# A two-layer decoder on one core: four softmax attentions in head pairs with feature-major outputs, and a gate stage of its own

## What was changed

`split_attention` becomes `long_attention` (xat0, rec1) and `short_attention` (att1, win1). The values get 32 columns of ones beside each head's 32 columns, so that a matmul gives the output and, 32 times over, its sums; 224 queries stream at once; two heads fill partitions 0 to 63 and 64 to 127 of one bank. ScalarE copies the pair out, GpSimd sorts values and sums into feature-major tiles, and VectorE takes the reciprocal and multiplies once for four heads. No result is turned. In the short form, maximum, exponential and row copies act on two heads at once, the score bank is single, and the 20 filler matmuls of each step are gone. The projections behind the attentions load features on partitions; the bias joins the residual on GpSimd, and `out2` gives its result feature-major (`chain`). `out3` becomes `gate_stage`: gate with features on partitions, blend, turn, norm, and the query's rotary partner by a permutation matmul in place of a second projection.

```diff
-                for t in chunks[c]:
-                    for a in range(NA):
-                        ins = nc.tensor.matmul(O[64 * a:64 * a + V1, 0:TP], V[u][:, t, h, :], PT[n % 2][:, t, a * TP:(a + 1) * TP],
-                                               start=(t == 0), stop=(t == nt - 1))
-                nc.tensor.transpose(Oq[:TP, 0:128], OT[n % 2][:, :], ident[:, :]).then_inc(o_done.sem, 1)
+                for t in quarter[j]:
+                    for i in range(2):
+                        ins = nc.tensor.matmul(O[64 * i:64 * i + 64, 0:T], V[u][:, t, 2 * (n % 2) + i, :], PT[n % 2][i][:, t, :],
+                                               start=(t == 0), stop=(t == nt - 1), skip_group_check=True)
...
+            def sort_out(it, n, made=None):
...
+                for i in range(2):
+                    h = 2 * (n % 2) + i
...
+                    nc.gpsimd.tensor_copy(val[w][32 * h:32 * h + 32, :], W[n % 2][64 * i:64 * i + 32, :]).then_inc(sorted_out.sem, 1)
...
+                    nc.gpsimd.tensor_copy(tot[w][32 * h:32 * h + 32, :], W[n % 2][64 * i + 32:64 * i + 64, :]).then_inc(sorted_out.sem, 1)
...
+            def body(it, first, last):
+                have = ok(first, last)
+                for n in pairs(last):
+                    for j in range(4):
+                        if have(n + 1):
+                            scores(it, n + 1, j)
+                        if j == 1 and have(n):
+                            rows_of_max(it, n, 1)
+                        if j == 3 and have(n + 1):
+                            rows_of_max(it, n + 1, 0)
+                        if have(n):
+                            scores_T(it, n, j)
+                        if have(n - 1):
+                            values(it, n - 1, j)
...
+                nc.scalar.activation(W[n % 2][:, :], O[:, 0:T], ACT.Copy).then_inc(o_out.sem, 1)
...
+                nc.vector.reciprocal(inv[:, cols], tot[G % GB][:, cols]).then_inc(inv_done.sem, 1)
...
+                nc.vector.tensor_tensor(o_sb[w][:, :], val[w][:, :], inv[:, :], ALU.mult).then_inc(norm_done.sem, 1)
...
+def short_attention(nc, stage, q, k, v, out, consts, mask=None):
...
+                nc.vector.tensor_reduce(nmax[w][:, :, :], S[:, :, 0:NA * T].rearrange("p i (a c) -> p i a c", a=NA), X, ALU.max,
+                                        negate=True).then_inc(max_done.sem, 1)
...
+                nc.scalar.activation(PT[n % 2][:, :, :, :].rearrange("p i t q -> p i (t q)"), ST[n % 2][:, :, 0:nt * T], ACT.Exp).then_inc(exp_done.sem, 1)
...
+def gate_stage(nc, stage, o1T, recT, wg, bg, res, y_out, wq, bq, swap, trig, q_out, consts):
...
+                    for k in range(2 * C):
+                        src = oT[w] if k < C else rec[w][0]
+                        ins = nc.tensor.matmul(lin[c % 2][:, 0:T], wg_sb[:, k, c * 128:(c + 1) * 128], src[:, k % C, :],
+                                               start=(k == 0), stop=(k == 2 * C - 1))
...
+                        ins = nc.tensor.transpose(tp[a][:TP, c * 128:(c + 1) * 128], dT[:, c, a * TP:(a + 1) * TP], ident[:, :])
...
+                    nc.tensor.matmul(per[c % 2][:, 0:T], swap_sb[:, :], qf[:, c, :], start=True, stop=True).then_inc(per_done.sem, 1)
...
-        lambda: token_stage(nc, "out1", B, T, TP, T, a, zs=[grouped(ctx1)], wz=a["xo0"], bz=a["xbo0"], res=rows(x1),
-                            norm=True, y_out=rows(x2), tm=[(a["wg0"], None, NE, router(lg0))]),
+        lambda: token_stage(nc, "out1", B, T, TP, T, a, zs=[cols_of(ctx1)], wz=a["xo0"], bz=a["xbo0"], res=rows(x1),
+                            norm=True, turned=True, y_out=rows(x2), tm=[(a["wg0"], None, NE, router(lg0))]),
```

More of the change, by code:

```diff
@@ L186, in token_stage @@
         wz_sb = r.sb("wz", [128, C * nz, D]) if nz else None
-        bz_sb = r.sb("bz", [tk, D]) if nz else None
-        res_sb = r.sb("res", [tk, nt, D]) if res is not None else None
+        bz_sb = (r.sb("bz", [128, C]) if chain else r.sb("bz", [tk, D])) if nz else None
+        res_sb = [r.sb(f"res{w}", [tk, nt, D]) for w in range(2)] if res is not None else None
         y = r.sb("y", [tk, nt, D]) if xT is None else None
@@ L192, in token_stage @@
         std, rstd, eps = r.sb("std", [tk, nt]), r.sb("rstd", [tk, nt]), r.sb("eps", [128, 1])
-        yT = [r.sb(f"yT{w}", [128, C, n]) for w in range(2)] if xT is not None else [r.sb("yT", [128, C, n])] * 2
+        yT = [r.sb(f"yT{w}", [128, C, n]) for w in range(2)] if xT is not None or chain else [r.sb("yT", [128, C, n])] * 2
         fm_o = [[r.sb(f"fo{w}{i}", [128, C, n]) for i in range(len(fm))] for w in range(2)]
@@ L315, in _, with add_bias @@
                         pool.memset(tm_o[w][i][:, :, :], 1.0).then_inc(const_set, 1)
-            for e in (y_free, fm_free, tm_free):
+            for e in (y_free, fm_free, tm_free, res_ready):
                 pool.sem_inc(e.sem, e.items * e.k)
-            def step(it, s, front, back):
-                if front and y_out is not None:
+            if res is not None:
+                pool.wait_ge(w_loaded, 16 * len(fixed))
+            def add_bias(it, s):
+                w = s % 2
+                pool.wait_ge(res_loaded[w].sem, res_loaded[w].at(it, s // 2))
+                pool.nop(nofuse=True)
+                for i in range(nt):
+                    nc.gpsimd.tensor_tensor(res_sb[w][:, i, :], res_sb[w][:, i, :], bz_sb[:, :], ALU.add).then_inc(res_ready.sem, 1)
+            def step(it, s, front, back):
+                if front and res is not None:
+                    add_bias(it, s + 1)
+                if front and chain:
+                    pool.wait_ge(F.dve_out.sem, F.dve_out.at(it, s + 1))
+                    pool.nop(nofuse=True)
+                    pool.dma_start(y_out(it * 2 + s + 1), yT[(s + 1) % 2][:, :, :]).then_inc(y_stored.sem, 16)
+                elif front and y_out is not None:
                     pool.wait_ge(y_ready.sem, y_ready.at(it, s + 1))
@@ L369, in job @@
                 if kind == "tpz":
-                    e, k = (mean_ready, i + 1) if gate and w == 1 else (z_loaded, z_loaded.k)
+                    e, k = z_loaded, z_loaded.k
                     pe.wait_ge(e.sem, e.at(it, s, k))
@@ L415, in step @@
                     job(it, s + 1, F, m)
-                for m in range(n_tpy) if back else []:
+                for m in range(n_tpy) if back and not turned else []:
                     job(it, s, K, m)
@@ L419, in step @@
                     job(it, s + 1, F, m)
+                for m in range(n_tpy) if back and turned else []:
+                    job(it, s, K, m)
                 for m in range(n_tpy, K.NJ) if back else []:
@@ L481, in _ @@
             run(act, step)
-        per = nt * (4 * gate + (res is not None) + norm) + norm
+        per = nt * norm + norm
         @block.vector
         def _(dve):
-            for e in (F.dve_out, K.dve_out, y_ready, var_ready, mean_ready, rope_ready, part_dve):
+            for e in (F.dve_out, K.dve_out, y_ready, var_ready, rope_ready, part_dve, t_out):
                 dve.sem_inc(e.sem, 2 * max(1, e.k))
@@ L518, in make_y @@
[L518 to L530, removed]
@@ new lines, in make_y @@
+                dve.wait_ge(std_ready.sem, std_ready.at(it, s))
+                own.done(nc.vector.reciprocal(rstd[:, :], std[:, :]))
+                dve.wait_ge(dve_step, own.last())
+                if y_out is not None:
+                    dve.wait_ge(y_free.sem, y_free.at(it, s - 1))
+                if n_tpy:
+                    dve.wait_ge(K.mm_done.sem, K.mm_done.at(it, s - 1, n_tpy))
+                for a in range(nt):
+                    nc.vector.tensor_scalar(y[:, a, :], t[:, a, :], mv[:, a, 0:1], rstd[:, a:a + 1],
+                                            ALU.subtract, ALU.mult).then_inc(y_ready.sem, 1)
@@ L1212, in _, with long_attention @@
             body(B - 1, False, True)
-def split_attention(nc, stage, npast, nk, kt, q, k, v, out, consts, shared=False, mask=None):
+def long_attention(nc, stage, npast, nk, kt, q, k, v, out, consts, shared=False):
     nt = nk // kt
[L1228 to L1233, removed]
+    ncb = nk // 2
+    halves = [list(range(0, 4)), list(range(4, nt))]
+    quarter = [halves[0][:2], halves[0][2:], halves[1][:len(halves[1]) // 2], halves[1][len(halves[1]) // 2:]]
+    GB = 2
+    NP = 2 * GB
     steps = npast * B * HG // GB
-    V1 = HD + 1
-    AHEAD = 2 if NC == 1 else 1
-    SA = 1 if NC == 1 else NA
     with ExitStack() as ctx:
         r = Room(nc, ctx, stage)
+        ident = r.sb("ident", [128, 128])
         identb = r.sb("identb", [128, 128], BF16)
@@ new lines, in _, with make_v @@
+                pool.memset(V[u][:, :, :, HD:64], 1.0).then_inc(ones_set, 1)
+                pool.wait_ge(ones_set, 2 * u + 2)
+            for e in (sorted_out, out_free, v_made):
+                pool.sem_inc(e.sem, e.items * e.k)
+            def make_v(it, G, pair=None):
+                u = G % GB
+                if pair is not None:
```

(217 more changed lines are left out.)

865 lines of the change are left out of this document (580 added, 285 removed).

## What the kernel has to compute

```python
# x: 8 sequences x 224 tokens x 512 features, 16 heads of 32; context 750 tokens; 2 past states of 1024 tokens
x = LN(x + self_attention_with_relative_positions(x))             # layer 0, not touched
x = LN(x + attention(q=x, k=ctx, v=ctx) @ Wo + bo)                # 750 keys           stages xat0, out1
x = LN(x + moe_ffn(x))                                            # top 2 of 8 experts, not touched
a = softmax(q k^T / sqrt(32)) v @ Wo + bo                         # 224 keys           stages att1, out2
r = mean over p in (0, 1) of softmax(rq rk_p^T / sqrt(32)) rv_p   # 2 x 1024 keys      stages pkv1, rec1
g = sigmoid(concat([a, r]) @ Wg + bg)
x = LN(x + a * (1 - g) + r * g)                                   #                    stage  out3
x = LN(x + windowed_attention(rope(x Wq), rope(ctx Wk)) @ Wo + bo)  # 65 keys of 224   stages wkv1, win1, out4
x = LN(x + moe_ffn(x))                                            # not touched
```

## Where the time went without the edit

| Engine | busy us | share of the span |
|---|---|---|
| TensorE matmul (PE) | 5618.2 | 85% |
| TensorE weight load (PEld) | 4088.3 | 62% |
| VectorE (DVE) | 2729.8 | 41% |
| ScalarE (ACT) | 2174.8 | 33% |
| GpSimd (POOL) | 853.2 | 13% |

### Profiler output for the unedited kernel

One profiled execution on the slowest core, in us unless ns is written; L12 is line 12 of the kernel. 1 busy time (PEld: TensorE's weight loads), 2 busy tenths in 40 slices (PEclk: granted clock), 3 DMA queues, 4 the chain that ended last, 5 costly groups with the idle time before them and its releaser, 6 DMA issues. The chain is left out here.

```text
span 6600.8 us, 123252 instructions
## 1 busy us (share of the span) xinstructions
PE 5618.2 (85%) x40156; PEld 4088.3 (62%) x40156; DVE 2729.8 (41%) x6989; ACT 2174.8 (33%) x5028; POOL 853.2 (13%) x1208
## 2 busy tenths in 40 slices
PE   9799654998489999949988799999996888965995
PEld 7566343665267777737554477777774666734774
DVE  1355443665311111134553466666663534530003
ACT  0355232554111111102652255555552214611110
POOL 1443132000210000012101100000000011002001
PEclk9899777999799999979999899999998999977998
DMA  3999365554222222133532565665653234423344
GB/s 106 238 266 235 106 197 132 123 123 107 56 102 93 90 72 97 58 123 95 129 101 95 127 136 131 138 135 132 139 125 92 75 93 102 95 79 117 145 145 147
DMA packets 760625, 808.11 MB, mean 122 GB/s; under 512 B 296876, under 2 KB 572593, under 8 KB 752273
## 3 DMA queue, kind: packets, MB, share of 16 engines
q1 hardware_dynamic: 679872, 611.40, 35.5%
q0 software_dynamic: 68832, 173.59, 9.2%
q10 hardware_dynamic: 11760, 21.11, 0.9%
HBM read 589.98 MB, written 215.65 MB: 122 GB/s over the span
## 5 line engine op out<-in xcount | busy, mean ns | idle before, releaser
L1530 DVE TENSOR_REDUCE rec_nmax<-rec_S 112x1 f32<-112x1024 f32 x512 | 627.0, 1225 | 361.0 <-PE rec_S L1365 361.0
L1853 PE MATMUL exp_ring<-exp_hT,exp_w 128*128 128x280 f32 x3072 | 731.8, 400 | 12.7 <-DVE exp_hT L1914 7.9
L1838 PE MATMUL exp_ring<-exp_xT,exp_w 128*128 128x280 f32 x3072 | 730.5, 400 | 4.5 <-DVE exp_o L1930 3.4
L1853 PEld LDWEIGHTS exp_ring<-exp_hT,exp_w 128*128 128x128 f32 x3072 | 581.2, 190 | 158.2 <-DVE exp_hT L1914 9.9
L1838 PEld LDWEIGHTS exp_ring<-exp_xT,exp_w 128*128 128x128 f32 x3072 | 584.0, 191 | 146.9 <-issue 4.5
L1472 ACT ACTIVATE rec_PT<-rec_ST 128x896 f32<-128x896 f32 x512 | 469.9, 918 | 404.3 <-PE rec_ST L1393 404.2
L1406 PE MATMUL rec_O<-rec_PT,rec_V 128*33 128x112 f32 x8192 | 493.0, 262 | 0.0
L1406 PEld LDWEIGHTS rec_O<-rec_PT,rec_V 128*33 128x33 f32 x8192 | 369.8, 111 | 126.6 <-issue 100.0
L1390 PE MATMUL rec_ST<-rec_Q,rec_K 96*128 96x224 bf16 x2048 | 439.0, 261 | 0.5 <-ACT rec_Q L1479 0.5
L1393 PE MATMUL rec_ST<-rec_Q,rec_K 98*128 98x224 bf16 x2048 | 436.5, 260 | 0.0
L381 PE MATMUL out_front<-out_wz,out_zT 128*112 128x512 f32 x768 | 372.9, 644 | 24.4 <-DMA out_fw<-in_xq 19.4
(11 more groups left out here) (342 smaller groups left out, 9617.1 us busy)
## 6 DMA issues: line engine op xcount, KB each, us to landing
exp_w<-in_w SPq DMA_DIRECT2D x64, 1024.0 KB, 8.9
rec_K<-scr_pk_h SPq DMA_DIRECT2D x192, 256.0 KB, 4.6
rec_V<-scr_pv SPq DMA_DIRECT2D x64, 528.0 KB
exp_w<-in_fc SPq DMA_DIRECT2D x32, 1024.0 KB, 8.6
exp_w<-in_pj SPq DMA_DIRECT2D x32, 1024.0 KB, 12.9
rec_K<-scr_pk_m SPq DMA_DIRECT2D x128, 256.0 KB, 5.1
xat_K<-scr_ck_h SPq DMA_DIRECT2D x96, 187.5 KB, 3.9
out_z<-scr_ctx SPq DMA_DIRECT2D x80, 224.0 KB, 5.2
```

The source lines that it names most:

```text
L1530: nc.vector.tensor_reduce(nmax[n % 2][:, turn:turn + 1], S[0][:, :, 0:ncb], mybir.AxisListType.XY, ALU.max, negate=True).then_inc(max_done ...
L1838: ins = nc.tensor.matmul(bank[:, :hc], w1s[:, c, f * 128:(f + 1) * 128], xT[:, c, s * hc:(s + 1) * hc], start=(c == 0), stop=(c == C - 1))
L1853: ins = nc.tensor.matmul(bank[:, :hc], w2s[:, f, c * 128:(c + 1) * 128], hT[:, f, s * hc:(s + 1) * hc], start=(f == 0), stop=(f == FC - 1))
```

## Measured

The kernel now needs 2.5% more time.

The changed kernel takes 6782.15 us (median of five runs, 6750.41 to 6790.78) against 6613.47: the ratio of its runs to those of before is 1.0248, with a 95% interval of 1.0233 to 1.0264. It is slower by 2.5%, where 7.3% faster was forecast. The profiled execution took 6750.41 us; its mean granted TensorE clock is 0.900 (0.925 before).

A forecast was written before the change was run, and what follows sets the result against it. TensorE's order of work was taken to bound the long attentions, but not matmul streaming the short ones. The terms summed to about 505 us, some left for stalls at stage starts and the single score bank: 6130 us, range 5990 to 6330.

The forecast's parts named there:

- Values side by side: Long attentions: 64-column values of two heads run side by side, so streaming 224 columns costs the same per head as before.
- The rival: Long attentions: values not side by side, 3.1 us a head for 1.8, about 510 us, near 6620 us; slower overall 0.03.
- The gain of not turning: Long attentions: dropping the turning of outputs and waits around it saves 0.45 us a head, 115 us rec1, 60 xat0.
- Short attentions: att1 and win1: two heads at once save ScalarE's fixed costs; 1.35 and 1.65 us a head, 85 and 95 us less.
- Projections: out1, out2, out4 lose the turning of inputs, about 80 us with shorter chains; gate stage some 70 us with waits.

## Looking back

### Why the prediction was wrong

**The main cause.** The change is slower because the long attentions reload their queries and keys too late. The scores run a pair of heads ahead where they ran one head ahead, with two groups of buffers as before. In the stage with 1024 keys a group's first use came 13.8 us after the first issue of its reload; now TensorE is ready for it after 10.3 us, and the reload takes about 12. TensorE waits at nearly every group of four heads (64 waits of 1.8 us in this stage, 30 of 2.5 us in that with 750 keys). Behind most waits of the stage with 750 keys, and about one in three of the other, it then runs at half clock for 3 us or more: the granted clock is 0.86 over the one and 0.96 over the other. With four groups of buffers and the order and arithmetic of the change the kernel took 6470.46 us, 2.1% faster than before, in place of 2.5% slower; the two stages fell from 1385 and 636 us to 1234 and 497, and no score waited for keys. With the waits kept but filled with filler matmuls the clock inside the stages stayed at 1.00 and they took 1345 and 571 us: of the 290 us that the short reach cost them, about 105 were the clock and 185 the waits.

The Trainium skill, TensorE: Matmul & The Clock Gate, section "HAM oscillation — how this bites in real kernels", describes waits for transfers that throw TensorE to half clock and back; this trace agrees in the stage with 750 keys, with 1.00 before the wait, 0.50 after it and 1.00 again.

**The step that failed.** The prediction costed one head's work on TensorE and took the loads to stay hidden: 115 and 60 us were to be gained in the two long attentions, and something was left for stalls at stage starts and for the single score bank. It did not ask how far ahead a reload starts once the pipeline's unit is a pair. Instead the keys came late at nearly every group, and the two stages lost 164 and 118 us. The margin before, 1.8 us (13.8 against 12.0), stood in no row of waits, since a wait that is just avoided has no row.

**Values side by side: right.** The values were expected to cost the same per head with 64 columns for two heads as with 33 for two halves; they take 0.91 us in a slot (half a head's share) against 0.90. The rival, that two heads would not run side by side and cost 510 us more, did not occur.

**The gain of not turning: mis-sized.** 0.45 us a head was expected from leaving out the turning and the waits around it; with loads out of the way the long stages took 1234 and 497 us, against 1221 and 518 before, so about nothing in sum. The turn itself was 0.16 us. The new order, second scores and then values, gave as much back: a head's two slots (a pair of heads is worked in four) take 4.82 us with four groups and 4.65 with the values first, in the slots in which nothing waits. With the values first, though, TensorE waits 1.01 us a pair for the copy of the single output bank and the long stages take 1318 and 525 us. That the difference in hand-overs is a drain of the array was not tried by itself. The Trainium skill, TensorEngine Tiling (Array Packing), section "Key Properties", says that changing the tiling mode drains the engine. The rows of the changed kernel fit that: the scores use all columns, the values half of them, and 0.1 us passes where eight scores give way to the values (0.89 us from start to start, for eight at 0.10). But with the values first TensorE changes over as often, so a price for each change does not by itself give the difference, and its cause stays open.

**Short attentions: half right.** The forecast was 1.35 us a head without a mask and 1.65 with the window, from 2.0 and 2.4 before. Those starting figures were too high: 238 and 278 us for 128 heads are 1.9 and 2.2, so part of the forecast 180 us was not there to gain. The one with the window came to 1.65 us a head as forecast (278 to 212 us, 95 forecast, 67 measured). The other fell only from 238 to 227 us (85 forecast), because its 20 filler matmuls a sequence were gone and it sank to half clock (granted 0.72 in its middle). With the fillers back it took 214 us at full clock, some 34 of them fillers, so 1.4 us a head. The forecast had seen the fillers as cover for waits and not asked what the clock does without them. VectorE's reciprocal of 224 columns took 1549 ns where 1.4 us was forecast; in a straight line the two short ones, 171 and 201 ns for 2 and 8 columns, give 1.3.

**Projections: the sign was wrong for two of four.** The stretch with the gate stage became 58 us shorter, where 70 was forecast. The two projections that add a residual, out1 behind the cross attention and out4 behind the windowed one, became 39 us longer in sum, since the bias now joins the residual on GpSimd behind the stores that GpSimd waits for; VectorE waited 185 us for it, in these two and in out0 of layer 0. Adding it one sequence earlier took 31 us off each, 35 off the way to the cross attention, where out0 lies, and the kernel to 6673.79 us. The forecast counted what TensorE sheds and not the new step's place in GpSimd's order.

### What to carry to other kernels

When the unit of a software pipeline grows, count again how much work lies between the release of a load's buffer and its first use, and compare it with the time from first issue to landing; the profile shows no row for a load that only just arrives in time. A wait on TensorE can cost more than its length: here 30 waits of 2.5 us cost 4.6 us each, and 64 of 1.8 us cost 2.4. Look at the granted clock behind it, in steps of 1 us. Before moving a step to an engine that is idle on average, read what that engine waits for just ahead of it.

### What the runs showed of the hardware that was not expected

- Full work did not always bring the clock back: in att1 without fillers it stayed at a granted 0.50 for some 75 us on end, while TensorE was busy 100% in steps of 1 us, a pair taking 4.5 us. The same instructions with 160 fillers ran at 1.00, and so did win1, which has no fillers in its steps either. What ends such a stretch was not tried.
- GpSimd's addition of 112x512 f32 took 1.26 us, where VectorE's took 0.69.
- GpSimd's copies of 32x224 in the long attentions took 0.36 to 0.37 us in 676 of 768 cases; the other 92 overlapped a VectorE operation on two tiles (at 4401.19 us the product of values and reciprocals) and took 0.95 to 1.35. The Trainium skill, SBUF — State Buffer, section "Who interferes with whom", says that GpSimd's reads contend with VectorE instructions with two SBUF inputs. The rows fit it; no run here took that overlap away.
